# Two ends of a phase: later turning of two weights in the first tile, and the next phase's splits inside the last one

## What was changed

At the start, u of tile 0 comes in four loads, W_k behind it and then mu, W_r and W_v. TensorE turns a quarter of W_k and a quarter of tile 0's x by turns, into eight PSUM buffers, and VectorE makes both parts of W_k. Tile 0's products for k begin, block by block, when W_k is split; W_r is turned behind the first of them and W_v behind the second, and ScalarE copies them inside the body of tile 0. The projection for dt moves from the third to the fourth product of tile 0.

In the last tile of the first phase SyncE loads the second phase's first x, ScalarE makes the high parts of W_in and rounds that x, and VectorE makes the low parts of W_in. Their buffers lie over those of W_k, W_r and the tiles' x, so they wait until these are done with. SyncE's waits for the last stores move to where the second phase reads what they store. The split of W_out, the decays and the convolution stay in their order in the second phase.

```diff
-        w_hi = {n: sb(f"w{n}_hi", [P, KD, DM], F32R) for n in "rkv"}
-        w_lo = {n: sb(f"w{n}_lo", [P, KD, DM], F32R) for n in "rkv"}
+        kr = sb("kr", [P, KD, T])
+        tr = sb("tr", [P, C, DM])
+        dec = sb("dec", [P, 2, N_DEC, C // 2, N_HEAD])
+
+        def front(i):
+            return ahead.front[:, i * KD * DM:(i + 1) * KD * DM].rearrange("p (k d) -> p k d", k=KD)
+
+        w_hi = {"k": front(0), "r": front(5), "v": sb("wv_hi", [P, KD, DM], F32R)}
+        w_lo = {"k": front(1), "r": front(6), "v": sb("wv_lo", [P, KD, DM], F32R)}
...
-        mixed = sb("mixed", [P, KD, T])
-        x_hi = {n: sb(f"x{n}_hi", [P, KD, T], F32R) for n in "rk"}
-        x_lo = {n: sb(f"x{n}_lo", [P, KD, T], F32R) for n in "rk"}
-        kr = sb("kr", [P, KD, T])
+        mixed = ahead.x_raw[:, 0:KD * T].rearrange("p (k t) -> p k t", k=KD)
+        x_hi = {"k": front(2), "r": front(7)}
+        x_lo = {"k": front(3), "r": front(8)}
...
+        xs_hi = front(4)
+        xs_lo = ahead.x_split[:, 0:KD * T].rearrange("p (k t) -> p k t", k=KD)
+        w_next = [ahead.weights(0), ahead.weights(1)]
...
+        ps_w = [*ps_r, *ps_v]
+        ps_x = [*ps_t, *ps_k]
...
-            sp_.dma_start(u[:, :, :], u_tile(0)).then_inc(u_loaded, 16)
-            for n in "krv":
-                sp_.dma_start(w_raw[n], W_SRC[n].rearrange("(o p) c -> p o c", p=P)).then_inc(w_loaded[n], 16)
+            def load_square(w):
+                sp_.dma_start(w_raw[w], W_SRC[w].rearrange("(o p) c -> p o c", p=P)).then_inc(w_loaded[w], 16)
+
+            def load_step_x(cols, low):
+                sp_.dma_start(ahead.step_x(ahead.x_raw, low),
+                              cols.rearrange("(k p) t -> p k t", p=P)[:, :, 0:ahead.W_STEP])\
+                    .then_inc(ahead.S["x_loaded"], 16)
+
+            for c in range(C):
+                sp_.dma_start(u[:, c, :], u_tile(0)[:, c, :]).then_inc(u_part[c], 16)
+            load_square("k")
+            sp_.dma_start(mu["k"][:, :], column(mu_k), allow_slow_non_contiguous=True).then_inc(mu_loaded, 16)
+            sp_.dma_start(mu["r"][:, :], column(mu_r), allow_slow_non_contiguous=True).then_inc(mu_loaded, 16)
+            load_square("r")
+            load_square("v")
...
+            sp_.wait_ge(x_stored, 32 * N)
+            sp_.wait_ge(guard_stored, 32 * n_batch)
+            sp_.wait_ge(lo_done, N * 2 * KD)
+            load_step_x(xh_cols, 0)
+            load_step_x(xl_cols, 1)
...
-            sp_.wait_ge(g_stored, 16 * (N - 1 + C))
-            sp_.wait_ge(x_stored, 32 * N)
-            sp_.wait_ge(guard_stored, 32 * n_batch)
-            sp_.wait_ge(rows_stored, 16 * N)
-            sp_.wait_ge(grow_stored, 16 * N)
-            sp_.wait_ge(dec_stored, 16 * N)
...
+            def next_high(k):
+                if k == 0:
+                    act.wait_ge(ahead.w_in_loaded, 16 * KD)
+                    act.wait_ge(k_done, N * KD)
+                elif k == 1:
+                    act.wait_ge(x_stored, 32 * N)
+                    act.wait_ge(dt_done, N)
+                elif k == 2:
+                    act.wait_ge(r_done, N * C)
+                nc.scalar.activation(w_next[0][:, k, :], ahead.w_in_raw[:, k, 0:W_DT], ACT.Copy)\
+                    .then_inc(ahead.S["w_hi_set"], 1)
+
+            def next_x():
+                act.wait_ge(ahead.S["x_loaded"], 32)
+                for low in range(2):
+                    for k in (0, 2):
+                        nc.scalar.activation(ahead.step_x(ahead.x_split, low)[:, k:k + 2, :],
+                                             ahead.step_x(ahead.x_raw, low)[:, k:k + 2, :], ACT.Copy)\
+                            .then_inc(ahead.S["x_set"], 1)
+
+            def first_weights(m):
+                if m == 0:
+                    weight_high("r")
+                    x_high(0, first_tile=True)
+                elif m == 1:
+                    weight_high("v")
+                    act.wait_ge(wdt_loaded, 16)
+                    nc.scalar.activation(w_dt[:, :, 0:N_HEAD], w_dt_raw, ACT.Copy).then_inc(wdt_hi_set, 1)
+                    act.wait_ge(ahead.params_loaded, 16 * ahead.N_SMALL)
+                    nc.scalar.activation(head_par[:, 0:N_HEAD], head_par[:, 0:N_HEAD], ACT.Exp).then_inc(neg_exp, 1)
+                    act.wait_ge(dtb_set, 1)
...
+                        if first_tile:
+                            first_weights(m)
...
+                    if last_tile and c < 2:
+                        next_high(c)
+                    if last_tile and c == 2:
+                        next_x()
+                if last_tile:
+                    next_high(2)
+                    next_high(3)
...
-            weight_high("k")
             high(0, "k", first_tile=True)
-            weight_high("r")
-            weight_high("v")
             high(0, "r", first_tile=True)
-            x_high(0, first_tile=True)
-            act.wait_ge(wdt_loaded, 16)
-            nc.scalar.activation(w_dt[:, :, 0:N_HEAD], w_dt_raw, ACT.Copy).then_inc(wdt_hi_set, 1)
-            act.wait_ge(ahead.params_loaded, 16 * ahead.N_SMALL)
-            nc.scalar.activation(head_par[:, 0:N_HEAD], head_par[:, 0:N_HEAD], ACT.Exp).then_inc(neg_exp, 1)
-            act.wait_ge(dtb_set, 1)
             body(0, True, False)
...
+                    if w == "k":
+                        dve.wait_ge(w_turned, k + 1)
+                        nc.vector.tensor_copy(w_hi[w][:, k, :], ps_w[k][:, :]).then_inc(wk_hi_set, 1)
+                        dve.wait_ge(wk_hi_set, k + 1)
+                    else:
+                        dve.wait_ge(w_hi_set, "rv".index(w) * KD + k + 1)
...
+            def next_low(k):
+                dve.wait_ge(ahead.S["w_hi_set"], k + 1)
+                nc.vector.tensor_tensor(w_next[1][:, k, :], ahead.w_in_raw[:, k, 0:W_DT],
+                                        w_next[0][:, k, :].bitcast(F32), ALU.subtract).then_inc(ahead.S["w_lo_set"], 1)
...
+                    next_low(0)
+                    next_low(1)
+                    next_low(2)
                     gated(n, 0)
+                    next_low(3)
                 gated(n, 1)
                 silu_gate(n, 0)
                 silu_gate(n, 1)
                 if not last_tile:
                     mix(n + 1, "r", between={1: lambda: gated(n, 2)})
+                    gated(n, 3)
+                    tails(n, first_tile)
                 else:
                     gated(n, 2)
-                gated(n, 3)
-                tails(n, first_tile)
-                if last_tile:
+                    tails(n, first_tile)
                     silu_gate(n, 2)
+                    gated(n, 3)
                     silu_gate(n, 3)
...
             mix(0, "k", first_tile=True)
+            mix(0, "r", first_tile=True)
             weight_low("r")
             weight_low("v")
-            mix(0, "r", first_tile=True)
...
+                q = "krv".index(w) * KD + k
+                if k == 0:
+                    pe.wait_ge(w_loaded[w], 16)
+                if q >= KD:
+                    pe.wait_ge(w_lo_set, q - KD + 1)
+                for o in range(KD):
+                    last = nc.tensor.transpose(ps_w[k][:, o * P:(o + 1) * P], w_raw[w][:, o, k * P:(k + 1) * P],
+                                               ident[:, :])
+                last.then_inc(w_turned, 1)
...
+                if not first_tile:
+                    pe.wait_ge(lo_done, n * 2 * KD + KD)
                 for m in range(KD):
-                    if m == 2:
+                    if m == (3 if first_tile else 2):
                         project_dt(n, first_tile)
                     if not (first_tile and m < 2):
                         pe.wait_ge(kr_done, n * KD + m - 1)
                     product(ps_k[m % 2][:, :],
                             lambda k: w_hi["k"][:, k, m * P:(m + 1) * P], lambda k: w_lo["k"][:, k, m * P:(m + 1) * P],
-                            lambda k: x_hi["k"][:, k, :], lambda k: x_lo["k"][:, k, :]).then_inc(k_done, 1)
+                            lambda k: x_hi["k"][:, k, :], lambda k: x_lo["k"][:, k, :],
+                            by_block=first_tile and m == 0).then_inc(k_done, 1)
+                    if first_tile and m < 2:
+                        for k in range(KD):
+                            turn_weight("rv"[m], k)
+                if first_tile:
+                    pe.wait_ge(w_lo_set, 3 * KD)
...
-            turn(0, first_tile=True)
-            for w in "krv":
-                turn_weight(w)
-            pe.wait_ge(w_lo_set, 3 * KD)
+            for k in range(KD):
+                turn_weight("k", k)
+                turn_first(k)
+            pe.wait_ge(w_lo_set, KD)
             body(0, True, False)
...
+        self.front = sb("front", [P, 2 * KD * W_DT], F32R)
+        self.x_raw = sb("x_raw", [P, 2 * KD * self.W_STEP])
+        self.x_split = sb("x_split", [P, 2 * KD * self.W_STEP], F32R)
...
-            load_x(0, True)
+            wov = w_out.rearrange("(j p) d -> p j d", p=P)
```

(125 more changed lines are left out.)

14 lines of the change are left out of this document (3 added, 11 removed).

## The computation

```python
xn = _layernorm(x, axis=-1)
# first phase: squared-relu feed-forward with token shift, as the gate
xr = mu_r * xn + (1.0 - mu_r) * xn_prev
xk = mu_k * xn + (1.0 - mu_k) * xn_prev
r = sigmoid(xr @ W_r.T)
g = _silu(r * (square(relu(xk @ W_k.T)) @ W_v.T))
# second phase: Mamba-2 layer
zxbcdt = xn @ W_in                     # z, xBC, dt
xBC = silu(conv1d(xBC, conv_w) + conv_b)   # depthwise, 4 taps
y = ssd(x * dt, A * dt, B, C, 64) + x * D
y = y * silu(z)
y = y * rsqrt(mean(y * y) + EPS) * norm_w
out = x + (y @ W_out) * g
```

## Where the time went without the edit

| | us |
|---|---|
| median of 3 runs | 2394.79 (2392.48 to 2401.56) |
| the profiled execution | 2397.55 |
| its span in the profile | 2395.8 |
| TensorE busy in it | 2315.7 (97%) |
| VectorE busy | 1826.2 (76%) |
| ScalarE busy | 1442.6 (60%) |

### Its profile

How to read it: one execution, slowest core, us unless ns; L and a number is a source line. 1 busy time by engine, 2 the same in 40 slices (tenths; PEclk the granted TensorE clock), 3 DMA queues, 4 the chain that set the end, 5 groups by cost and what they waited for, 6 DMA issues and landing times.

```text
span 2395.8 us, 51251 instructions
## 1 busy us (share of the span) xinstructions
PE 2315.7 (97%) x16720; PEld 1986.5 (83%) x16720; DVE 1826.2 (76%) x3357; ACT 1442.6 (60%) x3243; POOL 1143.4 (48%) x932
## 2 busy tenths in 40 slices
PE   4999999999967999999999999999999999999998
PEld 3777777777756898888899888898888888888887
DVE  4687877778756777877877877877877777877776
ACT  4555555555546666656666656666656666666662
POOL 2333434343312555555555555555555555555555
PEclk8999999999988999999999999999999999999999
DMA  6232332323233433344433344433344433344431
GB/s 192 90 124 93 110 110 91 129 91 129 74 124 131 147 120 115 118 156 150 150 116 115 118 157 151 148 118 115 116 157 152 148 118 115 119 156 151 148 118 54
DMA packets 158588, 301.48 MB, mean 126 GB/s; under 512 B 26464, under 2 KB 65376, under 8 KB 158048
## 3 DMA queue, kind: packets, MB, share of 16 engines
q1 hardware_dynamic: 158560, 301.13, 37.5%
HBM read 230.80 MB, written 70.29 MB: 126 GB/s over the span
## 4 chain that ended last, share of the span: by engine, by line
PE 66%; DMA 2%; ACT 1%; DVE 1%; issue 0%; POOL 0%; SPq 0%; POOLq 0%; ACTq 0%; DVEq 0%
PE s_proj L1541 26%; PE s_out L1541 15%; PE s_state_ps L1609 5%; PE s_state_ps L1541 4%; PE s_g_ps L1541 4%; PE s_pair L1597 3%; PE s_pair L1624 3%; PE s_out L1624 2%; PE s_pair L1639 2%; PE s_out L1639 2%; DMA ahead_w_in_raw<-cum_rows 1%; PE s_g_ps L1583 1%; ACT ahead_w_in_raw L1211 1%; PE s_pair L1649 0%; DMA s_gz<-in_L_attn_W_out 0%
## 5 line engine op out<-in xcount | busy, mean ns | idle before, releaser
L1343 DVE SCALAR_TENSOR_TENSOR ahead_w_in_raw<-s_proj,ahead_taps,ahead_w_in_raw 128x256 f32<-128x256 f32 x960 | 456.3, 481 | 172.2 <-ACT ahead_w_in_raw L1187 157.3
L1541 PE MATMUL s_proj<-s_x_hi,s_w_hi 128*128 128x260 f32 (+1 forms) x1792 | 532.5, 297 | 29.1 <-DVE s_w_lo L1379 20.3
L1541 PE MATMUL s_proj<-s_x_lo,s_w_hi 128*128 128x260 f32 (+1 forms) x1792 | 508.5, 284 | 0.0
L1541 PE MATMUL s_proj<-s_x_hi,s_w_lo 128*128 128x260 f32 (+1 forms) x1792 | 505.6, 282 | 0.0
L1541 PEld LDWEIGHTS s_proj<-s_x_hi,s_w_hi 128*128 128x128 f32 x1792 | 340.3, 190 | 40.2 <-DVE s_w_lo L1379 20.8
L1080 POOL TENSOR_TENSOR s_ct_grown<-s_ct_grown,s_ct 128x1024 f32<-128x1024 f32 x128 | 305.0, 2393 | 136.8 <-DMA s_ct_grown<-grow_rows 121.3
L1211 ACT ACTIVATE ahead_w_in_raw<-ahead_w_in_raw,s_cum 128x128 f32<-128x128 f32 x1024 | 325.3, 389 | 58.6 <-DMA ahead_w_in_raw<-cum_rows 58.2
L1541 PEld LDWEIGHTS s_proj<-s_x_lo,s_w_hi 128*128 128x128 f32 x1792 | 341.3, 190 | 9.9 <-issue 7.4
L1187 ACT ACTIVATE ahead_w_in_raw<-s_proj,ahead_tap_bias,ahead_taps 128x256 f32<-128x256 f32 x320 | 179.9, 562 | 272.9 <-DVE s_xs L1354 144.4
L1541 PEld LDWEIGHTS s_proj<-s_x_hi,s_w_lo 128*128 128x128 f32 x1792 | 341.0, 190 | 0.0
L1541 PE MATMUL s_out<-s_wo_hi,s_y_hi 128*128 128x512 f32 x512 | 203.8, 398 | 1.4 <-DVE s_y_lo L1414 1.4
(11 more groups left out here) (192 smaller groups left out, 5798.6 us busy)
## 6 DMA issues: line engine op xcount, KB each, us to landing
s_ct_grown<-grow_rows SPq DMA_DIRECT2D x128, 512.0 KB, 6.0
ahead_w_in_raw<-cum_rows SPq DMA_DIRECT2D x128, 512.0 KB, 5.3
s_xh<-xh_cols SPq DMA_DIRECT2D x32, 520.0 KB, 4.1
s_xl<-xl_cols SPq DMA_DIRECT2D x32, 520.0 KB, 5.1
f_u<-in_L_attn_u SPq DMA_DIRECT2D x16, 1024.0 KB, 5.1
xh_cols<-f_xs_hi SPq DMA_DIRECT2D x16, 1024.0 KB, 4.4
xl_cols<-f_xs_lo SPq DMA_DIRECT2D x16, 1024.0 KB, 6.9
s_gate<-gate_rows SPq DMA_DIRECT2D x32, 512.0 KB, 7.4
```

What stands on the lines that cost most here:

```text
L1343: nc.vector.scalar_tensor_tensor(acc[:, q % 2, :], proj_ps[q % 2][:, t + 1:t + 1 + T], taps[:, j, t:t + 1], acc[:, q % 2, :], ALU.mult, AL ...
L1541: last = nc.tensor.matmul(out, a(k), b(k), start=(k == 0 and j == 0), stop=(k == blocks - 1 and j == 2))
```

## Forecast, written ahead of the run

The prediction took TensorE to bound the steady tiles, with gains only at the first phase's two ends: 13 us at the start plus 5 net at the end, 2394.8 - 18 = 2377 us, range 2367 to 2386.

## Timing with the edit

The edit saved 1.1% of the run time.

The kernel takes 2370.73 us (2369.69 to 2371.9), the one before 2396.23 us beside it (the three runs above and one more): a ratio of 0.9891, with a 95% interval of 0.9874 to 0.9909. That is 25.5 us less, where 18 were forecast. The profiled execution of the kernel before, 2397.55 us, was slower than its median, which is a part of the difference between 27.3 and 25.5.

What follows compares the result with a forecast made beforehand.

Steps and rivals of the forecast that it cites:

- the steady tiles are left alone: Steady tiles of both phases: TensorE bounds them and the change does not alter them, so no gain was counted there.
- The start: Tile 0 of the first phase: first product near 19 us, products for r 13 us earlier.
- The trap at the end of the phase: Second phase's beginning: removing the 20.33 us wait gains little; TensorE stops again for the taps, and 14.4 us remain.
- The stall: Last tile of the first phase: the splits moved there nearly fit on VectorE, costing TensorE 2 us.
- the net: Between the phases: the load of W_out starts earlier, gaining 5 us with the stalls included.

## Afterwards

### Why the time came out lower than forecast

The 27.3 us between the two profiled executions divide up so: 16.9 at the start (the small matmul that turns dt in tile 0 at 47.45 and not at 64.37), 8.9 in the fifteen tile periods that follow, -0.8 in the rest of the last tile, 3.7 between the phases (from the last product for v to the third projection 30.71 us and not 34.37), and -1.3 in the rest of the second phase. The main causes of the measured 25.5 us are two: tile 0 no longer waits for W_r and W_v, which is the change's intent and is read from the traces (no run puts the old start back), and a side effect of its new buffers, shown by runs, by which the inputs of k and r lie at the same place within 256 B as their weights. With the inputs of k and r moved by 32 B in the new kernel, which takes that side effect away, it took 2377.64 us against 2394.26 before: 16.6 us less (13.4 to 21.3), near the 18 forecast. So the side effect is what carried the time below the forecast.

**That the steady tiles are left alone was wrong, and this is the step that failed.** The prediction took the change to leave them as they were, 40.91 us a tile. The period fell to 40.32, because the matmuls for k and r follow each other in 227 ns and no longer in 233.4. With two unused buffers put around the inputs in the old kernel, so that they begin on a multiple of 256 B like the weights, and nothing else changed, the period was 40.30 us and the kernel took 2384.94 us against 2393.66 (8.7 us less); with the inputs alone moved by 32 B in the new one, the period was 40.87 us. With inputs and weights both moved by 128 B it stayed at 40.32. So it is the relative place, by these runs, and not the shared buffer or the order of work. The chain of waits could not show it, because TensorE's waits in these tiles are the same before and after; only the spacing of the matmuls shows it, and the diff's new buffers were the one sign.

**The start was right in its mechanism and too small in its term.** The prediction expected the first product near 19 us, 22 earlier, and the products for r 13 us earlier, with 9 us between given back to the turning of W_r and W_v. The first product came later than that, at 23.01. The mix starts at 18.55, when GpSimd has made the first difference of a token and the one before it; the two mixes and the low part that overlap GpSimd's other differences take 1.43 to 1.52 us each on VectorE, and the mixes and low parts behind them 0.68 to 0.75. The first product then took 5.46 us, and the next one 3.00, since it ran at 1.2 GHz for most of its time. But of the 18.6 us won at the first product, 17.64 were still there at the first product for r: 1 us was given back and not 9. The turning and splitting of the two weights runs between the products for k, in about the time in which the old kernel waited 4.07 us for the low part of x and ran part of what followed at half clock (granted 0.66 from 50 to 60 us). The term was 13 and measured 17.6 at these products in the profiled pair. In all ten traces they start at 59.0 to 61.5 us with the old start and at 43.8 to 45.2 with the new one, 16.0 us apart in the mean.

**The trap at the end of the phase was right.** The wait of 20.33 us for the low weights, ahead of the second phase's first product, was forecast to give back little when its work moves. After the change TensorE does two projections early and waits 20.83 us for the convolution's taps. With the splits put back into the second phase, 9.96 us of VectorE and all, the kernel took 2370.57 us, against 2370.73 with them in the last tile. Moving them, with the load of the second phase's first x, gains 1.25 us at the third projection and costs 1.05 us in the last tile. The other 2.4 of the 3.7 us between the phases stand with the waits for the last stores: the first phase ends without their landing (from the last product for v to the second phase's first instruction 5.3 us and not 8.1). No run puts these waits back alone, so this part is read from the traces.

**The stall and the net were near.** 2 us of stall were charged and TensorE waited 0.94; 5 us net were forecast between the phases and 2.9 measured (3.7 less 0.8). The load of W_out was still 9.6 us from its issue to ScalarE's first use, as before.

**The sum** was 13 + 5 = 18 us. By the same two terms as measured in the profiled pair, 16.9 + 2.9, it is 19.8; the other 7.6 us (8.9 of the steady tiles less 1.3 in the second phase) were in no term. The 1.3 us lost in the second phase are not clear of chance: from the third projection to the end the old kernel and its three versions with unused buffers in the first phase, which have the same second phase, took 1659.3 to 1662.8 us in the profiled executions, and the kernel after 1662.0. A part of it may be the places of the second phase's operands, which the change moves too: its 512-column matmuls for the output are 233.5 ns apart and were 232.9, which is 0.9 us over 1,536 of them. No run tests this. The old kernel with the inputs on a multiple of 128 B shows how far one execution can mislead: its first phase ended 4.0 us earlier in the profile, but 2.4 of that were already there at tile 0's small matmul, and its median of 2394.04 us was that of the kernel before (2393.94).

### What to carry to other kernels

Work that is taken off a phase's beginning is worth what the next thing in line lets through: follow the engine behind the freed one (here ScalarE, which waits for the load of W_out and then works 14.4 us until the third projection can start) before counting the wait that vanishes. When an edit moves buffers, compare the spacing of the matmuls in a steady tile as well as the waits; 6 ns on 96 matmuls a tile made a third of this gain, and placing the two operands of these matmuls alike within 256 B gave it without the edit (8.7 us by two unused buffers). An address rule needs runs on both sides of each candidate unit: 64 B and 128 B both looked plausible here, and both fell.

### What the runs showed of the hardware

The spacing of the 512-column fp32r matmuls of this kernel, each with its own weight load, depends on where their two SBUF operands lie relative to each other: 227 ns at the same place within 256 B, 233 ns at 32 B apart, 232.5 at 128 B; at 64 B apart it was 229.5 ns where x streams and the weights are loaded (k), and 233 where x is loaded and the weights stream (r). In these two cases the sign of the offset differs as well (the streamed operand lies 64 B behind the loaded one or 64 B ahead of it), and no run tells the role from the sign. No run tells offsets above 256 B apart further than this: 256 B and 0 within 512 B gave the same 227.1 ns.

VectorE's mixes and low parts of 128x512 took 1.43 to 1.52 us while GpSimd made its differences (17.40 to 22.32 us of the timeline after the change) and 0.68 to 0.75 us when GpSimd was done with them.

The Trainium skill, "SBUF — State Buffer", section "Who interferes with whom", gives TensorE two independent SBUF read ports, one for the moving operand and one for the weight load. It names no dependence of the two on each other's addresses; the runs above show one of 6 ns, so here the measurement decides. Which part of the chip makes it, none of them shows.

The Trainium skill, "TensorE: Matmul & The Clock Gate", section "Back-to-back issue gap", has about 216 ns as the gap of an isolated 512-column matmul at full clock. The streams here, with a weight load for each matmul, need 227 ns at best; the 131 ns that the same section gives as the sustained spacing of such pairs is reached by none of them.
